# Layer 2 of a graph network: exponentials taken straight from PSUM with max factors, and values contracted four heads side by side

### What is the reference?

```python
h = (x @ W.T).reshape(n, H, D)                       # H = 8, D = 32, n = 4096
e_l = einsum('nhd,hd->nh', h, a_l)
e_r = einsum('nhd,hd->nh', h, a_r)
logits = leaky_relu(e_l[:, None, :] + e_r[None, :, :], negative_slope=0.2)
curv_pair = abs(curv_feats[:, None, :] - curv_feats[None, :, :])      # six features
logits = logits + gate * einsum('ijf,hf->ijh', curv_pair, Wc)
logits = where(adj > 0, logits, -1e9)
out = einsum('ijh,jhd->ihd', softmax(logits, axis=1), h).reshape(n, H * D)
```

### What does the change do?

The weight of an edge is written as a product: the exponential of the curvature products, read by ScalarE from PSUM, times the larger of a row factor and a column factor; the preparation takes the exponentials of those factors. VectorE does that maximum and product in one operation per head, in place. ScalarE takes ten of the sixteen differences of a step and VectorE six. Values are contracted four heads side by side, each head in a quarter of the array; the column of ones is no longer read. The weights of heads 0 to 3 are summed by a product with ones in every step; those of heads 4 to 7 are added up on VectorE and summed once per tile. There are two slots of values and two of weights in place of four, and TensorE's products run one step ahead of the contraction in place of two, all four chunks of a step together.

```diff
...
-            act.activation(q, shifted[:], ACT.Exp, scale=SLOPE).then_inc(s_q, 1)
             if not pair:
-                act.activation(knee, shifted[:], ACT.Exp, bias=top[:, 0:1], scale=POS).then_inc(s_factors, 1)
-                act.wait_ge(s_rows, 1)
-                act.activation(fi[:], fi[:], ACT.Exp, bias=top[:, 0:1]).then_inc(s_fi, 1)
+                act.activation(q, shifted[:], ACT.Exp, scale=SLOPE).then_inc(s_q, 1)
+            act.activation(knee, shifted[:], ACT.Exp, bias=top[:, 0:1], scale=POS).then_inc(s_factors, 1)
+            act.wait_ge(s_rows, 1)
...
     TJ = 4
+    AR = 2
     NT = NB // TJ
...
             def slot_in(it, t, k):
                 e = k // 2
                 if k % 2 == 0:
-                    dp = it * (NB // 2) + t * (TJ // 2) + e
-                    sp.wait_ge(s_b, dp * (2 * NCH) + 2 * NCH)
+                    sp.wait_ge(s_b, (number(it, t, k) - 2) * NCH + 16)
                     sp.dma_start(diff[KD:KD + R, e, :, :],
                                  pair["less_1"][bass.ds(it * IT2, IT2), bass.ds(t * (2 * JP) + e * JP, JP)]
                                  .rearrange("(g i) j -> i g j", i=R)).then_inc(s_m[e], 16)
@@ -926,23 +932,21 @@
                              .unsqueeze(1).broadcast_to([nh, G2, P])).then_inc(s_m[e], 16)
             def aux_in(it, t, k):
-                sp.wait_ge(s_pv, it * NB + t * TJ + k + 1)
-                sp.dma_start(aux[:, k, :], layer["aux"][bass.ds(t * TJ + k, 1), :, :]
-                             .rearrange("a p c -> (a p) c")).then_inc(s_in[k], 16)
-            with sp.Fori(0, NIT2) as it:
...
+            shift_in(1)
+            for it in range(NIT2):
+                for k in range(TJ):
                     slot_in(it, 0, k)
                     aux_in(it, 0, k)
...
-            def exp(it, t, k):
-                n = it * NB + t * TJ + k
-                act.wait_ge(s_t, n * NCH + NCH + 2)
-                flat = w[k].rearrange("p h n -> p (h n)")
-                act.activation(flat, flat, ACT.Exp).then_inc(s_e, 1)
...
+            def differences(it, t, e, half, groups):
+                for r in groups:
+                    g = half * HALF + r
+                    columns, col = difference_columns(it, t, e, g)
+                    ins = act.activation(diff[0:KD, e, g, :], columns, ACT.Relu, bias=ci[:, col:col + 1])
+                    if r == HALF - 1:
+                        ins.then_inc(s_da, 1)
+            def exp(it, t, k, c):
+                n = number(it, t, k)
+                act.wait_ge(s_b, n * NCH + c + 1 + 16)
+                if c == 0:
+                    act.wait_ge(s_pv, n + AR - 1)
+                    act.wait_ge(s_ws, n + 1)
+                act.activation(w[:, k % 2, :, c * P:(c + 1) * P].rearrange("p h (g i) -> p g h i", i=R),
+                               ps[:, 2 * (c % 2):2 * (c % 2) + 2, :].rearrange("p a (g h i) -> p (a g) h i", h=nh, i=R),
+                               ACT.Exp).then_inc(s_x, 1)
+            mine = range(HALF - ON_ACT, HALF)
+            def step(it, t, k, more=True):
+                e = k // 2
+                target = pair_after(it, t, e)
+                more = more and target[0] < NIT2
+                for c in range(NCH):
+                    exp(it, t, k, c)
+                    if more:
+                        differences(*target, k % 2, mine[2 * c:2 * c + 2] if c < NCH - 1 else mine[2 * c:])
+            act.wait_ge(s_c, 16 * (2 * NF + 5))
+            act.activation(ci[:], ci[:], ACT.Copy, scale=-1.0).then_inc(s_neg, 1)
...
-            def differences(it, t, e, part):
-                dp = it * (NB // 2) + t * (TJ // 2) + e
-                if part == 0:
-                    dve.wait_ge(s_b, dp * (2 * NCH) + 2 * NCH)
-                for g in range(part * PG, (part + 1) * PG):
-                    ins = dve.tensor_scalar(diff[0:KD, e, g, :], cj[:, bass.ds(t * (2 * JP) + e * JP, JP)],
-                                            ci[:, bass.ds(it * G2 + g, 1)], 0.0, ALU.subtract, ALU.max)
-                ins.then_inc(s_d, 1)
-            def add(it, t, k, chunks, more=True):
-                n = it * NB + t * TJ + k
-                dve.wait_ge(s_l, n + 1)
-                for c in chunks:
-                    part = (k % 2) * NCH + c
-                    if k < 2:
-                        differences(it, t, 1, part)
-                    elif isinstance(t, int) and t == NT - 1:
-                        if more:
-                            differences(it + 1, 0, 0, part)
-                    else:
-                        differences(it, t + 1, 0, part)
-                    dve.wait_ge(s_b, n * NCH + c + 1 + 16)
-                    l = w[k][:, :, c * P:(c + 1) * P].rearrange("p h (g i) -> p g h i", i=R)
-                    bank = 2 * (c % 2)
-                    b = ps[:, bank:bank + 2, :].rearrange("p a (g h i) -> p (a g) h i", h=nh, i=R)
-                    dve.tensor_tensor(l, b, l, ALU.add).then_inc(s_t, 1)
-            every = range(NCH)
...
+            def difference(it, t, e, half, r):
+                g = half * HALF + r
+                columns, col = difference_columns(it, t, e, g)
+                ins = dve.tensor_scalar(diff[0:KD, e, g, :], columns, ci[:, col:col + 1], 0.0, ALU.add, ALU.max)
+                if r == mine[-1]:
+                    ins.then_inc(s_dv, 1)
+            def step(it, t, k):
+                n = number(it, t, k)
+                e = (k + 1) // 2
+                if k == TJ - 1:
+                    target = pair_after(*pair_after(it, t, 1))
+                else:
+                    target = pair_after(it, t, e)
+                half = (k + 1) % 2
+                more = target[0] < NIT2
+                todo = list(mine) if more else []
+                dve.wait_ge(s_in[k % AR], number(it, t, k) // AR * 16 + 16 if isinstance(t, int) else (it * (NB // AR) + t * (TJ // AR) + k // AR) * 16 + 16)
+                dve.wait_ge(s_x, n * NCH + NCH + 2)
+                for q, h in enumerate(order):
+                    rows = w[:, k % 2, h, :]
+                    dve.scalar_tensor_tensor(rows, rowf[:, it % 2, h, :], knee[:, bass.ds(t * TJ + k, 1), h], rows,
+                                             ALU.max, ALU.mult).then_inc(s_w, 1)
+                    if q == 3:
+                        for r in todo[:2]:
+                            difference(*target, half, r)
+                        last_four = w[:, k % 2, 4:nh, :]
+                        dve.wait_ge(s_w, n * nh + 4)
+                        if k == 0 and isinstance(t, int) and t == 0:
+                            if it > 0:
+                                dve.wait_ge(s_summed, it)
+                            dve.tensor_copy(wsum[:], last_four).then_inc(s_ws, 1)
+                        else:
+                            dve.wait_ge(s_ws, n + 2)
+                            dve.tensor_tensor(wsum[:], wsum[:], last_four, ALU.add).then_inc(s_ws, 1)
+                for r in todo[2:]:
+                    difference(*target, half, r)
+            order = (4, 5, 6, 7, 0, 1, 2, 3)
...
-            def contract(k, pairs):
-                for p in pairs:
-                    for e in range(2):
-                        h = 2 * p + e
-                        ins = pe.matmul(ps[64 * e:64 * e + d + 1, OUT + p, :], aux[:, k, (d + 1) * h:(d + 1) * (h + 1)],
-                                        w[k][:, h, :], start=False, stop=False, skip_group_check=True)
+            def bias(it, t, k):
+                n = number(it, t, k)
+                e = k // 2
+                dp = it * (NB // 2) + t * (TJ // 2) + e
+                if k == 0 and isinstance(t, int) and t == 0:
+                    pe.wait_ge(s_r[it % 2], it // 2 * 16 + 16)
+                for c in range(NCH):
+                    if k % 2 == 0 and c % (NCH // 2) == 0:
+                        half = c // (NCH // 2)
+                        pe.wait_ge(s_dv, dp * 2 + half + 1)
+                        pe.wait_ge(s_da, dp * 2 + half + 1)
+                    if c == 0:
+                        pe.wait_ge(s_m[e], (it * NT + t) * 48 + 48)
+                    pe.wait_ge(s_x, n * NCH + c + 1)
+                    if c < 2 and k == 2 and it > 0 and isinstance(t, int) and t == 0:
+                        pe.wait_ge(s_tp, (it - 1) * 2 + c + 1)
+                    for g in range(CG):
+                        col = (g % 4) * P
+                        ins = pe.matmul(ps[:, 2 * (c % 2) + g // 4, col:col + P],
+                                        diff[0:KM, e, c * CG + g, (k % 2) * P:(k % 2 + 1) * P],
+                                        coef[:, it % 2, c * CG + g, :], start=True, stop=True)
+                    ins.then_inc(s_b, 1)
+            def contract(it, t, k):
+                n = number(it, t, k)
+                start = isinstance(t, int) and t == 0 and k == 0
+                for q, half in enumerate((1, 0)):
+                    if start and it > 0:
```

(258 more changed lines are left out.)

149 lines of the change are left out of this document (25 added, 124 removed).

### What did one profiled run look like?

The page is one execution under the profiler, slowest core; times in us unless marked ns, Lnnn a source line. Parts: engine busy times, 40 slices in busy tenths (PEclk is TensorE's granted clock), DMA queues, the critical chain, the costliest instruction groups (busy, mean ns, idle before and its releaser), DMA issues. The chain is left out here.

```text
span 6714.8 us, 102519 instructions
## 1 busy us (share of the span) xinstructions
PE 6007.7 (89%) x35651; PEld 3106.8 (46%) x35667; DVE 5115.6 (76%) x7885; ACT 3319.9 (49%) x4077; POOL 25.9 (0%) x50
## 2 busy tenths in 40 slices
PE   5997799986999939999999999999999997598898
PEld 3444222232222226666666666666666665322222
DVE  6676788877888757777777777777777775498898
ACT  2002011121111127767677676767767674478786
POOL 0000000000000000000000000000000000000000
PEclk8998899998999969999999999999999998799999
DMA  4551665535555443232323223232322322333332
GB/s 144 187 180 66 226 218 199 204 127 193 209 194 205 178 94 46 45 59 44 62 44 58 47 45 60 44 62 44 58 44 45 62 44 54 112 112 114 116 102 100
DMA packets 485906, 712.89 MB, mean 106 GB/s; under 512 B 36533, under 2 KB 410389, under 8 KB 477461
## 3 DMA queue, kind: packets, MB, share of 16 engines
q1 hardware_dynamic: 379070, 587.36, 33.3%
q10 hardware_dynamic: 100928, 52.44, 3.3%
q0 software_dynamic: 5760, 71.31, 2.8%
HBM read 609.30 MB, written 101.81 MB: 106 GB/s over the span
## 5 line engine op out<-in xcount | busy, mean ns | idle before, releaser
L1155 PEld LDWEIGHTS ps<-l_att_coef,l_att_diff 121*128 121x128 f32 x16384 | 1925.5, 193 | 921.3 <-issue 849.8
L1155 PE MATMUL ps<-l_att_coef,l_att_diff 121*128 121x128 f32 x16384 | 2112.9, 283 | 109.5 <-DMA l_att_coef<-shifts 47.3
L1049 DVE TENSOR_SCALAR l_att_diff<-l_att_cj,l_att_ci 96x256 f32 (+1 forms) x4096 | 1156.0, 343 | 103.2 <-ACT x L974 70.8
L1071 DVE TENSOR_TENSOR l_att_w<-ps,l_att_w 128x1024 f32<-128x1024 f32 x512 | 626.6, 1224 | 323.9 <-PE ps L1155 323.6
L1071 DVE TENSOR_TENSOR x<-ps,x 128x1024 f32<-128x1024 f32 x512 | 626.6, 1224 | 318.2 <-PE ps L1155 318.2
L660 DVE SCALAR_TENSOR_TENSOR l1a_att_w<-l1a_att_rowf,j_part,l1a_att_adj 128x1024 f32<-128x1024 f32 x512 | 622.1, 1280 | 100.3 <-PE ps L754 52.2
L660 DVE SCALAR_TENSOR_TENSOR l1b_att_w<-l1b_att_rowf,j_part,l1b_att_adj 128x1024 f32<-128x1024 f32 x512 | 622.1, 1280 | 97.8 <-PE ps L754 50.8
L974 ACT ACTIVATE x<-l_att_fi,j_part 128x512 f32<-128x512 f32 x1024 | 638.6, 707 | 91.2 <-DMA l_att_aux<-aux 91.2
L991 ACT ACTIVATE l_att_w<-l_att_w 128x4096 f32<-128x4096 f32 x128 | 463.2, 3618 | 421.6 <-DVE l_att_w L1071 413.0
L974 ACT ACTIVATE l_att_w<-l_att_fi,j_part 128x512 f32<-128x512 f32 x1024 | 643.1, 708 | 37.1 <-issue 32.3
L991 ACT ACTIVATE x<-x 128x4096 f32<-128x4096 f32 x128 | 463.4, 3620 | 397.0 <-DVE x L1071 397.0
(11 more groups left out here) (237 smaller groups left out, 3574.7 us busy)
## 6 DMA issues: line engine op xcount, KB each, us to landing
l_att_adj<-adj_t_dram SPq DMA_DIRECT2D x256, 512.0 KB, 3.2
l1a_att_adj<-adj_t_dram SPq DMA_DIRECT2D x128, 512.0 KB, 3.3
l1b_att_adj<-adj_t_dram SPq DMA_DIRECT2D x128, 512.0 KB, 3.3
l_att_diff<-less SPq DMA_DIRECT2D x128, 512.0 KB
l_att_aux<-aux SPq DMA_DIRECT2D x256, 132.0 KB, 2.1
l1a_att_arows<-adj_dram SPq DMA_DIRECT2D x16, 2048.0 KB, 9.9
less<-l1a_att_arows POOLq DMA_DIRECT2D x16, 2048.0 KB, 8.0
l1b_att_arows<-adj_dram SPq DMA_DIRECT2D x16, 2048.0 KB, 9.9
```

The lines of the kernel that those rows point to most:

```text
L1049: ins = dve.tensor_scalar(diff[0:KD, e, g, :], cj[:, bass.ds(t * (2 * JP) + e * JP, JP)], ci[:, bass.ds(it * G2 + g, 1)], 0.0, ALU.subtrac ...
L1071: dve.tensor_tensor(l, b, l, ALU.add).then_inc(s_t, 1)
L1155: ins = pe.matmul(ps[:, 2 * (c % 2) + g // 4, col:col + P], diff[0:KM, e, c * CG + g, (k % 2) * P:(k % 2 + 1) * P], coef[:, c * CG + g, :] ...
```

### How long did it take before?

| | |
|---|---|
| Median of three runs | 6722.9 us (6719.26 to 6723.31) |
| The profiled execution: time, span | 6716.47 us, 6714.8 us |
| Mean granted TensorE clock | 0.953 |
| Busy: TensorE, VectorE, ScalarE | 6007.7 us, 5115.6 us, 3319.9 us |
| Layer 2's products run from, to | 2514.2 us, 5638.0 us |
| L1155, products of layer 2 | 16384 records, 2112.9 us busy |
| L1139, contraction of layer 2 | 4096 records, 1068.7 us busy |
| L1071, VectorE's additions from PSUM | 1024, 1253.2 us busy |
| L1049, VectorE's differences | 4096, 1156.0 us busy |

### What did the forecast say?

The prediction took TensorE to bound layer 2: 410 us of added wait less 256 us gained is +154 us, with perhaps 15 us back at tile ends, giving 6860 us, range 6780 to 6950.

### Faster or slower?

The kernel now needs 7.0% more time.

| | before | after |
|---|---|---|
| Median | 6721.3 us (4 runs) | 7191.6 us (7186.8 to 7193.0, 4 runs) |
| Ratio, 95% interval | | 1.070 (1.068 to 1.072) |
| Span of the profiled execution | 6714.8 us | 7189.5 us |
| Layer 2's products, first to last start | 2514.2 to 5638.0 us | 2538.8 to 6111.0 us |
| Mean granted TensorE clock | 0.953 | 0.896 |

The change makes the kernel 470 us slower. Layer 2 accounts for it: its products run for 3572.2 us and not 3123.8, 448 us longer, and start 24.6 us later.

A forecast was written before the change was run, and what follows sets the result against it.

The forecast's parts named there:

- The mechanism: Layer 2: shift rows queue behind values held until the contraction two steps back, so TensorE waits once in each of 128 pairs.
- The wait: TensorE before layer 2's products: rows land 2.9 to 3.6 us after the contraction; about 3.2 us a pair, 410 us.
- The gain: Layer 2's contraction on TensorE: four heads side by side take 2.9 us, not 3.92; 1.0 us a step, 256 us.
- VectorE and ScalarE: Layer 2 steps: VectorE needs 9.3 us, below TensorE's 10.9; ScalarE is near it too, but below.
- The tile ends: Ends of tiles, about 100 us in the old kernel: may give 15 us back.

### Why was the prediction right in its direction and wrong in its size?

The main cause of the slowdown is the place of the shift rows (krow, one transfer for each step) in the transfer queue. With two slots of values (aux) in place of four, the queue holds at the values until the contraction two steps back has ended, and the rows that TensorE needs for its next products stand behind them. TensorE stood still for 589.4 us in front of those products. Changing only the order of the transfers, rows ahead of values, took the changed kernel from 7191.6 to 6293.3 us, 898 us less and 6.3% under the kernel before; and sending the second shift rows as late in the old kernel, with nothing else changed, made that one 790 us slower.

- **The mechanism was right.** The forecast said that the rows would leave after the contraction and TensorE would wait once in each of 128 pairs of steps. The trace shows that wait 119 times under this name.
- **The wait was mis-sized.** The forecast took the landing time of the values, 2.1 us, for the rows too, and put the wait at 3.2 us. It was 4.9 us: the rows left 0.7 us after the contraction, as forecast, but landed 3.9 us after their issue (median of 118 such transfers in the kernel after, by the steps of their semaphore). The trace of the kernel before held the same number: rows issued at 2715.59 landed at 2719.42, 3.8 us later, while the values issued at 2715.05 landed at 2717.10; the page gives no landing time for the rows. The two transfers have nearly the same size (132 and 128 KB), but the values go to 128 partitions and the rows, in pieces of 512 bytes, to eight. By the Trainium skill, "DMA: Bandwidth & Descriptors", section "Why a DMA increments its semaphore by 16 and not by 1", a transfer is spread over the largest number of engines, up to 16, that divides the outermost size on both of its sides, here eight for the rows. The trace agrees: after a first jump the rows' semaphore comes in eight steps (3339.83 to 3340.11 us in the kernel after), that of the values ahead of them in sixteen (3337.46 to 3338.17). That the smaller number of engines is what makes the rows slower was not tested.
- **The clock was left out.** The forecast has no term for it. In the wait the granted clock fell from 1.00 to 0.50, and the products behind it took 9.66 us and not 7.34: 2.3 us in a pair, some 295 us over 128 pairs. Filling the wait with products of constants in 112 of the pairs, and changing nothing else, kept the clock at 1.00 and took 258 us off, 2.3 us a pair.
- **The gain was mis-sized too.** The forecast gave 1.0 us a step for the contraction of four heads side by side. Undisturbed, a step takes 10.05 us and not 11.86, 1.8 us less, 463 us in all: the contraction with the sums fell from 3.9 to 2.7 us, and the four chunks of products from 7.9 to 7.3. The likely reason for the second part is that the chunks now run in a row and no longer alternate with contractions; no run tests it. The weight loads stand idle for 0.84 us ahead of each chunk that follows a contraction; before, that came four times a step, now once. The Trainium skill, "TensorEngine Tiling (Array Packing)", section "Key Properties", says that a change of the tiling mode drains the array. Those 0.84 us fit that, but do not show that the drain is what fills them.
- **VectorE and ScalarE were not the limit.** With the rows ahead of the values TensorE ran without waiting for them in the steady stretch, with VectorE at 9.5 us a step by the sum of its groups (forecast 9.3) and ScalarE at 8.4.

The sum by pairs of steps: 23.7 us before; 20.1 undisturbed, plus 4.9 of wait and 2.3 of lower clock, 27.3 after. The medians differ by 3.56 us, 456 us in 128 pairs. The products' start, 25 us later, brings most of the rest: the profiled spans differ by 475 us, the medians of the runs by 470. The tile ends give nothing back, where the forecast had 15 us: 16 median pairs leave some 14 us of an inner tile after and 13 before. The forecast, 256 us of gain less 410 of wait and 15 at the tile ends, had a loss of 137 us (6860 us). The wait was 218 us too small in it and the clock's 295 us were missing; that it was not further off is luck, since the gain, too, was 207 us too small.

### What carries over to other kernels?

In a queue that sends in order, a transfer that waits for a slot holds back all behind it: when slots are taken away, look at what stands behind the one that now waits, and who needs it next. A wait on TensorE's path costs its own length and what the clock does after it, 2.3 us on 4.9 here, so both belong in the sum. And a transfer's time is read from a transfer of the same shape, if need be from its semaphore: nearly the same bytes took 3.9 us here and not 2.1.

### What of the hardware was not expected

- 128 KB into eight partitions took 3.9 us from issue to landing in the kernels before and after, 132 KB into 128 partitions 2.1 and 2.2 us.
- After a wait of only 2.1 us (shift rows sent with the mask rows) products took 9.0 us, nearly as long as after 4.9 us (9.7); the granted clock was 0.57 to 0.58 from 1 to 5 us into them.
- Transfers that ScalarE issues can hold it. At a tile's end in the kernel after, six issues of row factors fill 9.85 us of its queue, its next exponential comes 9.91 us late, and TensorE's products wait 8.07 us for that. The idle row of the products puts 49.6 us down to waits for this exponential, in six waits. At the start of layer 2, fifteen such issues in a row fill 34.35 us, ScalarE's first differences come 34.83 us late, and the first products wait for them: it is the wait that ends last ahead of their start at 2538.8 us (2514.2 before). The timelines of the start and of a tile's end (ACT is ScalarE, ACTq the transfers that it issues):

```profile
2499.86 34.35 ACTq L974 DMA_DIRECT2D l_att_rowf<-irow  x15
...
2534.26 8.08 ACT L982 ACTIVATE l_att_diff<-l_att_cj,l_att_ci 96x256 f32<-96x256 f32 x20 [34.83 <-issue]
...
2538.75 16.91 PE L1181 MATMUL ps<-l_att_coef,l_att_diff 121*128 121x128 f32 x128 [62.15 <-ACT l_att_diff L982]
...
2986.06 9.85 ACTq L974 DMA_DIRECT2D l_att_rowf<-irow  x6
2996.03 1.02 ACT L992 ACTIVATE x<-ps 128x1024 f32<-128x1024 f32 x1 [9.91 <-issue]
...
2997.11 3.15 PE L1181 MATMUL ps<-l_att_coef,l_att_diff 121*128 121x128 f32 x13 [8.07 <-ACT x L992]
```
